# Attention over the batch axis: who adds up the weighted values of even positions

**Trace summary.** One profiled execution on the slowest core, in us unless ns is written; L12 is line 12 of the kernel. 1 busy time (PEld: TensorE's weight loads), 2 busy tenths in 40 slices (PEclk: granted clock), 3 DMA queues, 4 the chain that ended last, 5 costly groups with the idle time before them and its releaser, 6 DMA issues. The chain is left out here.

```text
span 3108.0 us, 48876 instructions
## 1 busy us (share of the span) xinstructions
PE 2442.8 (79%) x13688; PEld 1435.8 (46%) x13688; DVE 2216.7 (71%) x3855; ACT 1184.2 (38%) x2079; POOL 1561.0 (50%) x2146
## 2 busy tenths in 40 slices
PE   7887699999999999788886877776467774878644
PEld 4554244334344444266654655554244542755322
DVE  5777688778878788246652999999959996224535
ACT  2332166666666666545552222222111110431113
POOL 6777233334334334333330586888706775247762
PEclk9988699999999999889997998988578887989777
DMA  4554623333333333132225011111023323974215
GB/s 133 182 168 150 159 81 108 98 95 108 93 107 105 91 112 88 37 96 81 81 73 205 14 41 41 40 41 47 21 78 124 92 74 92 348 233 143 59 40 163
DMA packets 294292, 321.81 MB, mean 104 GB/s; under 512 B 56675, under 2 KB 242009, under 8 KB 292054
## 3 DMA queue, kind: packets, MB, share of 16 engines
q1 hardware_dynamic: 272854, 285.47, 29.7%
q0 software_dynamic: 21248, 33.95, 3.6%
HBM read 220.37 MB, written 122.69 MB: 110 GB/s over the span
## 5 line engine op out<-in xcount | busy, mean ns | idle before, releaser
L788 DVE TENSOR_REDUCE att_neg<-att_ps_ring 128x1 f32<-128x512 f32 (+3 forms) x1216 | 745.8, 656 | 187.9 <-PE att_ps_ring L690 151.6
L757 ACT ACTIVATE att_probs<-att_ps_t 128x1024 f32<-128x1024 f32 (+3 forms) x768 | 582.2, 808 | 367.0 <-PE att_ps_t L707 362.2
L687 PE MATMUL att_ps_ring<-att_K,att_Q 96*128 96x512 bf16 (+3 forms) x1536 | 453.1, 337 | 32.9 <-DMA att_V<-v_aug 30.0
L707 PE MATMUL att_ps_t<-att_Q,att_K 99*128 99x512 bf16 (+3 forms) x1536 | 357.6, 328 | 21.3 <-issue 14.0
L721 PE MATMUL att_ps_o<-att_probs,att_V 128*32 128x512 f32 (+3 forms) x3072 | 330.7, 503 | 1.7 <-POOL att_probs L664 1.0
L663 POOL TENSOR_TENSOR att_beat<-att_idle 128x1 f32<-128x1 f32 x512 | 99.7, 195 | 407.5 <-ACT att_probs L757 406.8
L687 PEld LDWEIGHTS att_ps_ring<-att_K,att_Q 96*128 96x128 bf16 x1536 | 145.8, 98 | 338.0 <-DVE att_neg L788 228.4
L1309 POOL TENSOR_TENSOR ax_pv<-ax_v,ax_pr 128x2048 f32<-128x2048 f32 x60 | 221.0, 3683 | 15.4 <-DVE ax_o L1576 13.2
L1794 POOL DMA_INDIRECT slots_x<-rt_to_send,rt_to_slot x160 | 185.9, 1162 | 50.2 <-issue 50.2
L664 POOL TENSOR_SCALAR_AFFINE_SELECT att_probs<-att_probs 128x256 f32<-128x256 f32 x512 | 207.9, 406 | 0.2
L690 PE MATMUL att_ps_ring<-att_mask_q,att_identb 128*128 128x128 bf16 x1024 | 204.5, 225 | 0.0
(11 more groups left out here) (249 smaller groups left out, 4708.8 us busy)
## 6 DMA issues: line engine op xcount, KB each, us to landing
q_parts<-qkv_parts SPq DMA_DIRECT2D x64, 384.0 KB, 3.7
att_Q<-q_parts SPq DMA_DIRECT2D x192, 128.0 KB, 2.7
att_K<-q_parts SPq DMA_DIRECT2D x192, 128.0 KB, 2.7
v_aug<-qkv_va SPq DMA_DIRECT2D x16, 1024.0 KB, 6.6
att_V<-v_aug SPq DMA_DIRECT2D x32, 512.0 KB, 4.6
att_inv_wide<-inv_d SPq DMA_DIRECT2D x32, 512.0 KB
ex_wgu<-fn_expert_gate_up_w_dram SPq DMA_DIRECT2D x64, 256.0 KB, 3.9
qkv_xin<-in_L_attn_x_dram SPq DMA_DIRECT2D x16, 512.0 KB, 6.6
```

The costliest lines, as they stand in the source:

```text
L687: mm = pe.matmul(bank[:, at * w:(at + 1) * w], Q[s.slot][0:KROWS, j, i * P:(i + 1) * P], K[s.slot][0:KROWS, j, HALF * c:HALF * c + w], sta ...
L707: mm = pe.matmul(ps_t[:, hp, x, 0:w], K[s.slot][0:KROWS + SPLITS, j, kt * P:(kt + 1) * P], Q[s.slot][0:KROWS + SPLITS, j, q0:q0 + w], star ...
L757: act.activation(probs[:, a % BUFS, 2 * hp:2 * hp + 2, 0:w], ps_t[:, hp, :, 0:w], ACT.Exp, scale=SCALE).then_inc(exp_done, 1)
L788: dve.tensor_reduce(neg[:, c, :].rearrange("p (j i) -> p j i", i=KT)[:, heads.start:heads.stop, i], bank[:, 0:len(heads) * w].rearrange("p ...
```

**Starting point.**

| what | value |
|---|---|
| time, median of 3 (range) | 3108.18 us (3107.16 to 3108.78) |
| profiled execution, own time / span | 3109.46 us / 3108.0 us |
| granted PE clock, mean, of full | 0.883 |
| busy over the span: PE, DVE, ACT, POOL | 79%, 71%, 38%, 50% |
| this phase's steps, start of POOL's normalization, first to last (7 steps) | 1747.2 to 2205.4 us |
| window 2005 to 2070 us: PE, DVE, ACT, POOL busy | 50.52, 63.76, 17.96, 52.87 of 65 us |
| granted PE clock in that window | 0.90 |
| window 2135 to 2200 us (last step with scores): PE, DVE busy; clock | 31.04, 64.10 of 65 us; 0.70 |

**Computes.**

```python
q, k, v = heads(q), heads(k), heads(v)              # 16 heads of 16
scores = einsum('btd,bsd->bts', q, k) + einsum('btd,tsd->bts', q, rel_k)
probs = softmax(scores, axis=-1)                    # 8 x 8 for each row and head
attn = einsum('bts,bsd->btd', probs, v)
return einsum('tbe,oe->tbo', attn, out_w) + out_b
x = layernorm(x + attention(x))
```

**Change tried.** For even positions PE takes over the last addition: instead of turning `o`, it multiplies each of the four terms in `pv` by the identity and accumulates the products in PSUM, four matmuls in place of a transpose for each half of the channels. For odd positions DVE adds up as before, in every second call. So `pv[0]` is freed by PE and `pv[1]` by DVE. In the tail PE sums both: four terms of POOL's products for even positions, eight terms of DVE's own products (`prod`) for odd ones; DVE's `add_own` is gone.

```diff
@@ -1186,8 +1186,8 @@
         sc = m.sb("sc", [P, S1, S1, H])
         mx, den, inv = m.sb("mx", [P, S1, H]), m.sb("den", [P, S1, H]), m.sb("inv", [P, S1, H])
         pr = [m.sb(f"pr{u}", [P, S1, S1, H]) for u in range(2)]
+        o = [m.sb(f"o{u}", [P, C]) for u in range(2)]
         pv = [m.sb(f"pv{u}", [P, S1, H, D]) for u in range(2)]
-        o = [m.sb(f"o{u}", [P, C]) for u in range(2)]
         oT = [m.sb(f"oT{u}", [P, CC, P]) for u in range(2)]
         res = [m.sb(f"res{u}", [P, S1, C]) for u in range(2)]
         stat, mean = m.sb("stat", [P, S1, 6]), m.sb("mean", [P, S1, 2])
@@ -1225,6 +1225,12 @@
         split_set, rows_in = m.sem("split_set"), m.sem("rows_in")
         block = ctx.enter_context(nc.Block())
         CONSTS = 4 + HC
+        ODDS = S1 // 2
+        PVS = 2 * S1
+
+        def pv_done(s, k):
+
+            return PVS * s.n + 2 * (k + 1)
         SOFT = 5
 
         @block.sync
@@ -1300,22 +1306,25 @@
                 pool.wait_ge(rstd_set, 3 * s.n + 2)
                 pool.tensor_tensor(offset[:, :], mean[:, :, 0], neg_rstd[:, :], ALU.mult).then_inc(rstd_set, 1)
 
-            def weighted(s, t, k, summed):
+            def weighted(s, t, k, freed, value):
 
                 if t == 0:
                     pool.wait_ge(in_set, S1 * (s.n + 2))
-                at_least(pool, o_set, summed)
+                at_least(pool, freed, value)
                 pool.wait_ge(prn_set, s.n + 1)
                 pool.tensor_tensor(pv[k % 2][:, :, :, :], v[s.slot][:, :, :].rearrange("p s (h d) -> p s h d", d=D),
                                    pr[s.slot][:, t, :, :].unsqueeze(3).to_broadcast([P, S1, H, D]), ALU.mult).then_inc(pv_set, 1)
-                pool.wait_ge(pv_set, 2 * (S1 * s.n + k) + 1)
+                pool.wait_ge(pv_set, PVS * s.n + 2 * k + 1)
                 pool.tensor_tensor(pv[k % 2][:, 0:S1 // 2, :, :], pv[k % 2][:, 0:S1 // 2, :, :], pv[k % 2][:, S1 // 2:S1, :, :],
                                    ALU.add).then_inc(pv_set, 1)
 
             def outputs(s):
 
                 for t in range(S1):
-                    weighted(s, t, t, S1 * s.n + t - 1)
+                    if t % 2 == 0:
+                        weighted(s, t, t, o_turned, S1 * s.n + t - 1)
+                    else:
+                        weighted(s, t, t, o_set, ODDS * s.n + t // 2)
                     if t == 1 and not (isinstance(s.n, int) and s.n == 0):
                         scale(s.plus(-1))
 
@@ -1329,7 +1338,10 @@
 
             steps(pool, body)
             for k in range(S1 // 2):
-                weighted(last, 2 * k, k, S1 * last.n + (k - 1 if k < 2 else 2 * k - 3))
+                if k == 1:
+                    weighted(last, 2 * k, k, o_set, ODDS * last.n)
+                else:
+                    weighted(last, 2 * k, k, o_turned, S1 * last.n + (-1 if k == 0 else 2 * k - 3))
                 if k == 0:
                     scale(last.plus(-1))
             scale(last)
@@ -1396,11 +1408,22 @@
                         mm = fill(s, tt, ps_q[:, tt, :], 0, C)
                         mm.then_inc(q_made, 1)
 
-            def out(s, t):
-                pe.wait_ge(o_set, S1 * s.n + t + 1)
+            def out(s, t, parts=None, terms=None):
+
+                summed = parts is None and t % 2 == 1
+                if summed:
+                    pe.wait_ge(o_set, ODDS * s.n + t // 2 + 1)
+                elif parts is None:
+                    pe.wait_ge(pv_set, pv_done(s, t))
+                    parts, terms = pv[t % 2], S1 // 2
                 at_least(pe, h_set, S1 * s.n + t)
                 for c in range(CC):
-                    mm = pe.transpose(ps_oT[:, c * P:(c + 1) * P], o[t % 2][:, c * P:(c + 1) * P], ident[:, :])
+                    if summed:
+                        mm = pe.transpose(ps_oT[:, c * P:(c + 1) * P], o[t // 2 % 2][:, c * P:(c + 1) * P], ident[:, :])
+                        continue
+                    for k in range(terms):
+                        mm = pe.matmul(ps_oT[:, c * P:(c + 1) * P], parts[:, k, :, :].rearrange("p h d -> p (h d)")[:, c * P:(c + 1) * P],
+                                       ident[:, :], start=(k == 0), stop=(k == terms - 1))
                 mm.then_inc(o_turned, 1)
                 pe.wait_ge(oT_set, S1 * s.n + t + 1)
                 for c in range(CC):
@@ -1428,8 +1451,11 @@
                 inputs(s.plus(1) if more else None, s, None if first else s.plus(-1))
 
             steps(pe, body)
-            for t in range(S1):
-                out(last, t)
+            for i in range(S1 // 2):
+                pe.wait_ge(pv_set, pv_done(last, i))
+                out(last, 2 * i, pv[i % 2], S1 // 2)
+                pe.wait_ge(own_set, i + 1)
+                out(last, 2 * i + 1, prod[i % 2], S1)
 
         @block.scalar
         def _(act):
@@ -1468,7 +1494,7 @@
                         copy = act.activation(kd[s.slot][:, t, C:KR], ps_rel[:, 0:FK - FD], ACT.Copy)
                     if values is not None:
                         if t == 0:
-                            at_least(act, pv_set, 2 * S1 * (values.n - 1))
+                            at_least(act, pv_set, PVS * (values.n - 1))
                         copy = act.activation(v[values.slot][:, t, :], ps_in[:, t % 2, C:2 * C], ACT.Copy)
                     copy.then_inc(in_set, 1)
                     if before is not None and t >= LAG:
@@ -1493,7 +1519,7 @@
             def body(s, first, more):
                 inputs(s.plus(1) if more else None, s, None if first else s.plus(-1))
                 act.wait_ge(soft, SOFT * s.n + 3)
-                at_least(act, pv_set, 2 * S1 * (s.n - 1))
+                at_least(act, pv_set, PVS * (s.n - 1))
                 act.activation(pr[s.slot][:, :, :, :], sc[:, :, :, :], ACT.Exp, scale=SCALE).then_inc(exp_done, 1)
                 if not first:
                     for t in range(S1 - LAG, S1):
@@ -1569,16 +1595,16 @@
                 for t in range(S1):
                     dve.bn_aggr(mean[:, t, :], stat[:, t, :]).then_inc(stat_set, 1)
 
-            def add_up(s, t, k):
-
-                dve.wait_ge(pv_set, 2 * (S1 * s.n + k + 1))
-                at_least(dve, o_turned, S1 * s.n + t - 1)
-                dve.tensor_reduce(o[t % 2][:, :], pv[k % 2][:, 0:S1 // 2, :, :].rearrange("p s h d -> p (h d) s"), AX.X, ALU.add).then_inc(o_set, 1)
+            def add_up(s, t):
+
+                dve.wait_ge(pv_set, pv_done(s, t))
+                at_least(dve, o_turned, S1 * s.n + t - 3)
+                dve.tensor_reduce(o[t // 2 % 2][:, :], pv[t % 2][:, 0:S1 // 2, :, :].rearrange("p s h d -> p (h d) s"), AX.X, ALU.add).then_inc(o_set, 1)
 
             def outputs(s, t):
 
-                if t < S1:
-                    add_up(s, t, t)
+                if t < S1 and t % 2 == 1:
+                    add_up(s, t)
                 if t > 0:
                     residual(s, t - 1)
 
@@ -1608,24 +1634,16 @@
                     dve.wait_ge(prn_set, STEPS)
                     dve.wait_ge(in_set, S1 * (STEPS + 1))
                 if i >= 2:
-                    dve.wait_ge(o_set, S1 * last.n + 2 * i - 2)
+                    dve.wait_ge(o_turned, S1 * last.n + 2 * i - 2)
                 dve.tensor_tensor(prod[i % 2][:, :, :, :], v[last.slot][:, :, :].rearrange("p s (h d) -> p s h d", d=D),
                                   pr[last.slot][:, 2 * i + 1, :, :].unsqueeze(3).to_broadcast([P, S1, H, D]), ALU.mult).then_inc(own_set, 1)
-
-            def add_own(i):
-                t = 2 * i + 1
-                dve.wait_ge(own_set, i + 1)
-                dve.wait_ge(o_turned, S1 * last.n + t - 1)
-                dve.tensor_reduce(o[t % 2][:, :], prod[i % 2][:, :, :, :].rearrange("p s h d -> p (h d) s"), AX.X, ALU.add).then_inc(o_set, 1)
 
             weigh(0)
             for i in range(S1 // 2):
                 if i + 1 < S1 // 2:
                     weigh(i + 1)
-                add_up(last, 2 * i, i)
                 if i > 0:
                     residual(last, 2 * i - 1)
-                add_own(i)
                 residual(last, 2 * i)
             residual(last, S1 - 1)
             norm(last)
```

**Forecast.** DVE looked like the limit, with PE close behind in steady steps. Gains of 6 to 7 us in six steps, about 7 in the step without projections and 5 in the tail sum to 18 to 19: 3,089 us, range 3,076 to 3,101.

**After the run.** The edit hardly moved the run time (+0.42%).

The changed kernel took 3124.55 us (median of 5 runs, 3118.96 to 3127.42), beside 3108.47 us of the kernel before: a ratio of 1.0042, 95% interval 1.0029 to 1.0055. It is slower by 16 us; 19 us faster was forecast.

The account below looks back on a forecast made before the run.

Parts of the forecast that it names:

- That DVE's saving wouldn't count in the steady steps, as PE stands close behind: Six steady steps: DVE's 7.5 us a step not expected as gain, since the softmax needs PE's output of position 5.
- 0.7 us more for an even position: PE's sum of each even position: six matmuls more, taken as 0.7 us, two such positions before the softmax.
- About 1 us of gain in a steady step: Steady steps: about 1 us left as gain in each, 6 to 7 us in six steps.
- 3 us for PE's sooner start on position 1: Steady step: PE reaches position 1 about 21 us into the step, some 3 us before it takes it today.
- About 1 us for the lower clock after the new wait: PE in a steady step, after its new wait at position 1: about 1 us lost to the lower clock.
- GpSimd's chain stays inside: Step without projections for a next one: GpSimd's chain of some 54 us was to stay inside it.
- The last step, without projections for a next one, gives 7 us: Step without projections: PE is idle there, so DVE's whole saving of about 7 us was to count.
- The tail, the outputs that are left after the last step, gives 5 us: Tail: PE needs about 11 us for two positions after GpSimd's last products, without DVE's sums between; 5 us less.
- The strongest way to slower: 1.4 us for six matmuls more, and 3 us a step: Steady steps: PE mostly at low clock, each step 3 us longer, kernel near 3,115 us; slower at all had 0.06.

**Why the prediction was wrong.**

It forecast 19 us less, and the kernel became 16 us slower; 9.5 us of that lie in the changed phase. The main cause is what the sums cost on PE. DVE can't start a step's softmax before it has added the residual of position 5, for which it needs PE's output. Each even position costs PE 1.57 us more, and two of them lie ahead of that point. With three quarters of PE's sum left out of the changed kernel, a steady step went from 68.14 to 64.95 us; 66.17 was the step before the change. With matmuls of this price put into the kernel before, and nothing else changed, it went to 70.86 us (68.52 in the one step in which the sum of position 0 didn't put off position 1). DVE's 7.5 us a step were saved; its waits for PE grew from about 0.5 to 8.5 us.

- **That DVE's saving wouldn't count in the steady steps, as PE stands close behind.** Right, and the runs bear it out: DVE's busy time fell from 63.8 to 55.8 us in a window of 65, and the step didn't shorten.
- **0.7 us more for an even position.** This is the step that failed. It priced six fp32 matmuls more, for a position's two halves, at 0.7 us. But an fp32 matmul runs as two instructions where a transpose runs as one, so it was 16 instructions for 2, and 1.57 us. For the two positions ahead of the softmax that is 1.7 us more than was reckoned. The trace of the kernel before had a sign of it: the two fp32 matmuls of each output stand in it as four.
- **About 1 us of gain in a steady step.** The forecast's own terms don't give it: 3 us for PE's sooner start on position 1, less 1.4 for two even positions, less 1 for the clock, is 0.6 us, or 3.6 in six steps and not 6 to 7. The 3 us were too much as well: PE came to position 1 2.3 us sooner. Beside DVE's sum of position 1 its output there also waits for DVE's residual of position 0, which comes behind that sum.
- **About 1 us for the lower clock after the new wait.** Roughly right, 0.8 us. With idle matmuls in the place of PE's wait at position 1 PE's chain from there became 1.3 us shorter, the step 1.7 us, and the kernel took 3113.35 us.
- **GpSimd's chain stays inside.** This was said of the last step and silently taken for all. GpSimd's buffer is now freed by PE, which is late: GpSimd waited 4.9 and 2.0 us a step, and its last products ran beside the softmax, whose first operation took 3.91 us for 3.3 before. With a third buffer for GpSimd's products the step was 66.09 us and that operation took 1.91 us. The Trainium skill, in "SBUF — State Buffer", section "SBUF: two separate sides", says that a DVE instruction with two SBUF inputs contends with a GpSimd instruction that reads SBUF, for a pair of ports which one holds while the other is blocked. The trace agrees: the operation takes 1.91 us alone, and begun while GpSimd computes, it ends 1.8 us after GpSimd's instruction, whether that makes 3.91 us or, in the last step, 5.18.
- **The last step, without projections for a next one, gives 7 us.** It gave 3.8 us. The softmax came 5.8 us sooner, not 7, as DVE waited 1.2 us for PE's output of position 5. Behind its start 2.0 us were lost, nearly all in its first operation, 5.18 us beside GpSimd for 3.35 before.
- **The tail, the outputs that are left after the last step, gives 5 us.** It took 3.1 us more. PE was to need 11 us for two positions behind GpSimd's last products, and two positions took 9.9, from its start on them to the last residual. But it came to them only 8.7 us after the products were ready, as each output before had cost 4.3 us for an even position and 6.1 us or more for an odd one, in a row. The last residual came 18.7 us behind the products (15.6 before the change). With the old tail put back it took 52.75 us for 55.87.
- **The strongest way to slower: 1.4 us for six matmuls more, and 3 us a step.** The outcome was of this kind, and its sizes were near, but the reason was another: it needed most of the step at the low clock, and the price is 1.57 us at the full one. It got a chance of 0.06.

For the steady steps the terms now add up, in us a step: 2.3 less, as PE comes to position 1 sooner; 3.1 more for two even positions; 0.8 more for the low clock behind the wait; 0.4 less, which was PE's slack; 0.7 more for the softmax beside GpSimd (its three operations went from 6.44 to 7.17 us). The sum is 1.9 us, and 2.0 was measured.

**What to carry to other kernels.**

Before work moves from a busy engine to the next one, count the instructions that it becomes there, by a row of the same operation and type, not of a like one: an fp32 matmul with the identity isn't a transpose. Where two engines hand each other results in program order, what can be moved is the second engine's slack at the hand-over (here about half a microsecond) and what the move lets it start sooner (here 2.3 us), and a share of busy time shows neither. And when a buffer's consumer changes, look again at when its producer ends, and at what then runs beside it.

**What the hardware showed.**

Not expected were these. An fp32 matmul with 128 moving columns ran as two instructions, and a transpose as one: 16 instructions took 1.95 us and 2 took 0.38, and 14 more of them at the full clock put off what followed by 1.56 us, 0.11 us each. 13 idle bf16 matmuls into a wait of 3.2 us brought the granted clock of a 65 us window from 0.89 to 0.97 and the step down by 1.7 us: work that does nothing made the kernel faster, 1.0013 of the kernel before (1.0002 to 1.0023) for 1.0042 (1.0029 to 1.0055). And an fp32 operation of DVE on two SBUF tensors took 1.91 us with GpSimd idle; when it began beside an instruction of GpSimd, it ended 1.8 us after that one (3.35, 3.91 and 5.18 us), and GpSimd's next instruction, begun in between, took 3.9 us for 2.36.
